# Exchanging the PSUM copies of two engines in the attention heads

**Profile.** How to read it: one execution, slowest core, us unless ns; L and a number is a source line. 1 busy time by engine, 2 the same in 40 slices (tenths; PEclk the granted TensorE clock), 3 DMA queues, 4 the chain that set the end, 5 groups by cost and what they waited for, 6 DMA issues and landing times.

```text
span 6127.6 us, 67057 instructions; the slowest of 8 cores (6098.2 to 6127.6 us)
## 1 busy us (share of the span) xinstructions
PE 3966.4 (65%) x20050; PEld 1934.8 (32%) x20400; DVE 2194.0 (36%) x4462; ACT 1320.7 (22%) x2780; POOL 328.0 (5%) x581
## 2 busy tenths in 40 slices
PE   0555556555555555555553555998698869986986
PEld 0222222223333333333321222444243424443343
DVE  2223222544444444444442223332333233323333
ACT  0000000023222322322220001332233223223322
POOL 0000000000000000000000000111111111111111
PEclk9777778876666666666665777999899989998998
DMA  4111021000000000000003012987698769867975
GB/s 122 44 28 28 18 59 62 18 8 8 4 4 6 6 6 4 8 4 4 4 27 111 35 35 68 279 277 246 200 276 261 243 203 276 259 214 240 273 248 188
DMA packets 209874, 674.49 MB, mean 110 GB/s; under 512 B 30272, under 2 KB 30784, under 8 KB 205440
## 3 DMA queue, kind: packets, MB, share of 16 engines
q1 hardware_dynamic: 130608, 359.51, 18.7%
q0 software_dynamic: 78928, 310.68, 16.6%
HBM read 653.05 MB, written 16.78 MB: 109 GB/s over the span
## 4 chain that ended last, share of the span: by engine, by line
PE 34%; DMA 29%; DVE 17%; issue 12%; ACT 6%; DVEq 1%; SPq 0%; ACTq 0%; POOL 0%; POOLq 0%
DMA stg_gp<-up_l 18%; PE pD L1068 5%; DMA stg_gp<-down_c 5%; PE pPT L526 4%; PE pOP L864 4%; DVE PTsb L752 4%; PE pO L729 4%; DVE stats L710 3%; PE pQA L362 3%; ACT Ebuf L778 3%; PE pPT L745 2%; DVE ubf L229 2%; PE pS L692 2%; DMA stage<-ow_l 2%; PE pS L703 2%
## 5 line engine op out<-in xcount | busy, mean ns | idle before, releaser
L729 PE MATMUL pO<-PTsb,vtm 128*128 128x128 bf16 x2176 | 296.3, 282 | 680.5 <-DVE PTsb L752 679.7
L997 PE MATMUL pU<-OX,ubf 128*128 128x512 bf16 x2756 | 643.1, 384 | 141.9 <-DVE ubf L229 138.0
L988 PE MATMUL pG<-OX,gbf 128*128 128x512 bf16 x2760 | 638.6, 382 | 132.7 <-ACT gbf L226 130.0
L1068 PE MATMUL pD<-h_fm,dbf 128*128 128x512 bf16 x2756 | 622.1, 382 | 83.6 <-DVE dbf L229 75.9
L229 DVE CAST ubf<-stg_gp 128x1024 bf16<-128x1024 f32 x352 | 244.7, 695 | 878.9 <-DMA stg_gp<-up_l 874.1
L997 PEld LDWEIGHTS pU<-OX,ubf 128*128 128x128 bf16 x2816 | 269.3, 98 | 506.4 <-issue 210.5
L729 PEld LDWEIGHTS pO<-PTsb,vtm 128*128 128x128 bf16 x2176 | 185.0, 121 | 770.0 <-issue 767.5
L988 PEld LDWEIGHTS pG<-OX,gbf 128*128 128x128 bf16 x2816 | 277.0, 98 | 465.7 <-issue 138.4
L752 DVE CAST PTsb<-pPT 128x512 bf16<-128x512 f32 (+3 forms) x640 | 368.3, 605 | 125.6 <-PE pPT L745 124.3
L1068 PEld LDWEIGHTS pD<-h_fm,dbf 128*128 128x128 bf16 x2816 | 272.3, 98 | 421.0 <-issue 120.9
L526 PE MATMUL pPT<-rmsqa_fm,qbw_bf 128*128 128x512 bf16 x1129 | 274.3, 401 | 142.1 <-DVE qbw_bf L191 138.2
(11 more groups left out here) (132 smaller groups left out, 4227.8 us busy)
## 6 DMA issues: line engine op xcount, KB each, us to landing
stg_gp<-up_l POOLq DMA_DIRECT2D x352, 512.0 KB, 6.2
stg_sy<-gate_l SPq DMA_DIRECT2D x352, 512.0 KB, 6.4
stg_sy<-down_c SPq DMA_DIRECT2D x128, 512.0 KB, 5.8
stg_gp<-down_c POOLq DMA_DIRECT2D x128, 512.0 KB, 5.3
stg_sy<-down_c SPq DMA_DIRECT2D x64, 384.0 KB, 7.0
stg_gp<-down_c POOLq DMA_DIRECT2D x64, 384.0 KB, 4.3
stage<-x SPq DMA_DIRECT2D x64, 256.0 KB, 3.8
stage<-ow_l SPq DMA_DIRECT2D x64, 256.0 KB, 3.2
```

Of the source, the lines that this page charges most:

```text
L729: P.op("tensor", lambda e, kt=kt, bb=bb, sl=sl, nkt=nkt: e.matmul(pO[:, 0:128], vtm[:, kt * 128:(kt + 1) * 128], PTsb[sl][:, bb * 128:(bb ...
L988: P.op("tensor", lambda e, wi=wi, d=d, gc0=gc0: e.matmul(pG[wi][:], gbf[wi][:, d * 128:(d + 1) * 128], OX[:, d * S + gc0:d * S + gc0 + 512 ...
L997: P.op("tensor", lambda e, wi=wi, d=d, gc0=gc0: e.matmul(pU[wi][:], ubf[wi][:, d * 128:(d + 1) * 128], OX[:, d * S + gc0:d * S + gc0 + 512 ...
L1068: P.op("tensor", lambda e, di=di, hh=hh, jj=jj, ii=ii: e.matmul(pD[di][:], dbf[hh][:, jj * 128:(jj + 1) * 128], h_fm[:, ii * 512:(ii + 1) ...
```

**Old kernel.**

| What | Value |
|---|---|
| times of the two timed runs | 6115.94 and 6456.27 us |
| time of the profiled execution | 6129.18 us |
| span of the profiled execution (slowest core, core 6) | 6127.6 us |
| spans of the eight cores | 6098.2 to 6127.6 us |
| busy over the span: TensorE / VectorE / ScalarE | 3966.4 / 2194.0 / 1320.7 us |
| stretch of the heads, by the first and last PTsb copy | from 1283 to 3194 us |
| busy in 2000 to 3000 us: TensorE / VectorE / ScalarE | 570.44 / 445.36 / 290.34 us of 1000 |
| mean granted TensorE clock in 2000 to 3000 us (1 is full) | 0.66 |
| share of DMA in 2000 to 3000 us | 0.02 |

**Computes.**

```python
kv = rmsnorm(ckv, kv_a_ln_w) @ kv_b_w.T          # latent 512 -> per head K (128) and V (128)
k_nope, v = kv[..., :NOPE], kv[..., NOPE:]
query = concat([q_nope, q_pe], -1)                # 128 + 64
key_s = concat([k_nope, broadcast(k_pe)], -1)
scores = einsum('bhqd,bhkd->bhqk', query, key_s) * SCALE
scores = where(causal, scores, -inf)              # S = 2048, 16 heads
probs = softmax(scores)
attn = einsum('bhqk,bhkd->bhqd', probs, v)
x = layernorm(x + attn @ o_w.T)
x = layernorm(x + ffn(x))                         # silu(gate) * up, then down; 5632 wide
```

**Patch.** The copies of K and V from PSUM go from ScalarE to VectorE. The copies of the transposed probabilities go from VectorE to ScalarE. The semaphores follow; nothing else moves.

```diff
-                        P.w("scalar", tMM, tMM.n)
-                        P.op("scalar", lambda e, pb=pb, piece=piece: e.copy(
-                            kfm[:, piece * 512:(piece + 1) * 512], pW[pb][:]), inc=sAct)
-                        pw_free[pb] = (sAct, sAct.n)
-                        kpr[piece] = (sAct, sAct.n)
+                        P.w("vector", tMM, tMM.n)
+                        P.op("vector", lambda e, pb=pb, piece=piece: e.tensor_copy(
+                            kfm[:, piece * 512:(piece + 1) * 512], pW[pb][:]), inc=vE)
+                        pw_free[pb] = (vE, vE.n)
+                        kpr[piece] = (vE, vE.n)
                     P.w("vector", tMM, tMM.n)
                     vw_ready = load_cast(kvbv_l[h], kvw_bf, 0, LAT)
...
-                        P.w("scalar", tMM, tMM.n)
-                        P.op("scalar", lambda e, pb=pb, tch=tch: e.copy(
-                            vtm[:, tch * 128:(tch + 1) * 128], pW[pb][:, 0:128]), inc=sAct)
-                        pw_free[pb] = (sAct, sAct.n)
-                    kv_ready = sAct.n
+                        P.w("vector", tMM, tMM.n)
+                        P.op("vector", lambda e, pb=pb, tch=tch: e.tensor_copy(
+                            vtm[:, tch * 128:(tch + 1) * 128], pW[pb][:, 0:128]), inc=vE)
+                        pw_free[pb] = (vE, vE.n)
+                    kv_ready = vE.n
...
                             def emit_pv(sl, b0, bn, ev):
                                 nonlocal first_pv
-                                P.w("tensor", vE, ev)
+                                P.w("tensor", sAct, ev)
                                 if first_pv:
-                                    P.w("tensor", sAct, kv_ready)
+                                    P.w("tensor", vE, kv_ready)
...
-                                P.w("vector", tTR, tTR.n)
-                                P.wf("vector", pts_free[sl])
-                                P.op("vector", lambda e, bn=bn, sl=sl: e.tensor_copy(
-                                    PTsb[sl][:, 0:bn * 128], pPT[sl][:, 0:bn * 128]), inc=vE)
-                                ppt_free[sl] = (vE, vE.n)
+                                P.w("scalar", tTR, tTR.n)
+                                P.wf("scalar", pts_free[sl])
+                                P.op("scalar", lambda e, bn=bn, sl=sl: e.copy(
+                                    PTsb[sl][:, 0:bn * 128], pPT[sl][:, 0:bn * 128]), inc=sAct)
+                                ppt_free[sl] = (sAct, sAct.n)
                                 if pvq is not None:
                                     emit_pv(*pvq)
-                                pvq = (sl, b0, bn, vE.n)
+                                pvq = (sl, b0, bn, sAct.n)
```

**Outcome.** New time over old: 0.931, so faster.

The changed kernel takes 0.931 of the time of the kernel before (95% interval 0.925 to 0.936); its profiled execution took 5670.73 us, with a span of 5669.2 us on the slowest core, against 6129.18 and 6127.6 us. The median of all its timed runs, 5764.55 us, lies within the forecast range only because it contains runs in which the cores of one die were granted a lower clock; the ratio leaves those out.

A forecast was written before the change was run, and what follows sets the result against it. No engine is full in the heads; a ring of waits bounds them. From 6116 us, 290 less for maxima, 30 less for the faster copy, 30 more for K and V gave 5826; 10 for clock: 5815, range 5735 to 5900.

The forecast's parts named there:

- Direction and mechanism: In the heads, moving the PTsb copy to idle ScalarE, beside VectorE's maxima, makes it faster by over 2%, chance 0.93.
- The wait behind VectorE: In the heads, the PTsb copies stand on VectorE behind the maxima; moving them saves 18 us a head, 290 us.
- the clock: TensorE in the heads idles less, so its granted clock, 0.66, may rise; 10 us taken for that.
- No new limit: In the block shown, maxima would be done near 1959.2 us, ahead of the earlier OX near 1960.5, so not limiting.
- The faster copy: The PTsb copy takes 586 instead of 684 ns on ScalarE: 2 us a head, 30 us.
- The cost of the K and V copies on VectorE: V weights' cast behind the last K copy (0.6 us a head) and V's matmuls waiting for copies cost 30 us.
- The strongest way to the other side: Denser heads lower the clock from 0.66 towards 0.5, some 350 us more, ending near 6180 us; chance of slower 0.02.

**Why the prediction was right, and where its size was off.**

The forecast was 5815 us from 6116, a ratio of 0.951; the measured ratio is 0.931. The profiled execution, 5670.73 us, lies below the lower end of the range, 5735, and so does 0.931 of 6116 us. Direction and mechanism were right; the gain was forecast as 301 us, and the heads alone gave 434.

**The main cause.** The copy of a block's transposed probabilities stood on VectorE, in program order, behind work for a newer block. On ScalarE, which was idle at that time, it starts as soon as the transposes are done. The time from the end of the exponentials to the first such copy fell from 34.0 to 7.4 us a head, 425 us in 16 heads. When ScalarE's copies were made to wait for VectorE's maxima, with nothing else changed, that time was 37.9 us, and the kernel took 1.005 of its time before the change.

**The wait behind VectorE: right in size.** The prediction measured this wait from the end of a block's first transposes to their copy, and put the maxima there at 18 us a head, 290 us in all. By the same measure it fell from 24.8 to 4.8 us a head, 20.0 less, 319 us. In the kernel before, the maxima on this path lasted 19.7 us a head from the end of the diagonal matrix to the end of the last one, and the copy overlapped 1.1 us of that.

**The term that was mis-sized: the clock.** The prediction took 10 us for the higher TensorE clock. In the changed kernel the granted clock of the heads rose from 0.66 to 0.79; a matmul of 512 score columns, which takes about 0.63 us at the lower of the two levels (1.2 GHz) and 0.38 us at the upper (2.4 GHz), was at the upper level in more of the heads. Two stretches of the path hold TensorE's work: from the copy of the product with V (pO) to the end of the next block's first transposes, and from the first copy of the transposed probabilities to the next copy of pO. In the changed kernel they took 32.9 and 36.4 us a head. With ScalarE's copies made to wait for the maxima, where the clock was back at 0.65, they took 35.5 and 38.5 us, 4.7 us a head more, some 75 us in 16 heads. That all of this is the clock was not isolated, since the two kernels differ in the wait as well.

Added matmuls in TensorE's idle time, without a change of order, brought the clock to 0.86 and shortened the same two stretches by 4.8 and 2.2 us a head. Only the second counted, because the copy still stood behind VectorE: the kernel took 0.992 of its time, and its heads lost 48.4 us. So the clock and the move of the copies gain together: sooner transposes are worth something only when their copy no longer waits for VectorE.

**What the prediction did not name.** Between the exponentials and the maxima VectorE also makes their sum, its reciprocal and the diagonal matrix, 157, 164 and 254 ns long, one after the other. With the copies of the changed kernel held back until the diagonal matrix was done, but not for the maxima, 11.05 us a head came back (18.46 against 7.41 us), and the heads took 132 us more. They are part of what the move gains. They do not explain the whole miss: in the kernel before, the diagonal matrix ended only 4.5 us a head after the first transposes and the exponentials, and the wait as a whole was forecast nearly right.

**No new limit: partly wrong.** The prediction said that the maxima would not become the new limit, reading a late block whose scores fill four PSUM banks. There it held: the maxima ended at 1905.3 us and pO was copied at 1905.81. Over all blocks it did not. The time from the copy of pO to the first exponentials rose from 2.4 to 6.6 us a head, since in blocks with one to three banks the exponentials now wait for the negated maximum. That takes back 67 us.

**The faster copy: right.** Forecast as 2 us a head, from 684 to 586 ns. With the order put back and the clock at 0.65, the stretch from the first copy to pO's was 38.46 instead of 40.85 us a head: 2.4 us.

**The cost of the K and V copies on VectorE: right in kind.** The prediction set 30 us. The stretch of K and V, from the last copy of pO to the first scores of the next head, grew from 13.5 to 14.8 us, since the cast of V's weights stands behind the last K copy: 20 us in sum. The first block of a head gained 1.5 us, which the prediction did not count, so that the two nearly cancel. With the copies of the transposed probabilities moved alone the ratio was 0.932, so this half of the change is worth nothing that the times show.

**The strongest way to the other side** was that denser heads would lower the clock towards 0.5. The opposite happened: where TensorE idled less, the granted clock rose, in the changed kernel and in the one with added matmuls.

**The account.** Per head in us: first copy earlier after the exponentials -26.6, exponentials waiting for maxima +4.2, from the first copy to pO -4.5, K, V and first block -0.2; together -27.1, times 16 is -434 us, the measured loss of the heads. The first two can also be read as -20.0 for the wait after the transposes and -2.5 for transposes that end sooner after the copy of pO. Against the forecast, the wait gave about 30 us more, the clock about 65, and K, V and the first block, which together cost nothing, about 33.

**What to carry to other kernels.**

When an engine's queue holds a copy that the critical ring needs, list all that stands ahead of it in program order back to the last event it really waits for; small operations in a dependent chain belong on that list, here worth up to 11 us a head beside some 18 for the maxima. Move such a copy to an engine that idles at that moment, and then read on every block size which other wait ends last, since the work left behind becomes the next limit for some of them. The low granted clock in a stretch full of waits was here mostly their sign: raising it alone gave under 1%, shortening the waits raised it as well, and only then did the faster transposes shorten the path.

**What the runs showed of the hardware that was not expected.**

Three small dependent operations on one engine, a sum of up to four columns, a reciprocal of one and a scaling of 128 (157, 164 and 254 ns), took more than their durations: 0.86 us from the start of the first to the end of the last, on average over the 256 blocks of the kernel before, for 0.58 us of work. In the late block of the kernel before it was about 1.2 us (1955.70 to 1956.92), with a wait of 0.53 us ahead of the scaling; that is among the longest.

Added matmuls cost TensorE 162 us of busy time (1098.96 to 1261.40) and yet shortened the kernel, with the granted clock higher. A wait on another engine's semaphore in front of each copy was dearer than the same order inside one queue, by 3.9 us a head (37.93 against 34.00 us), although the awaited work was the same.
